# Attention-weighted sums in two bursts of sixteen matmuls in place of four of eight, in a four-layer graph network on Trainium2

## What was changed

Within a set the sums of key blocks 0, 1, 2, 3 were issued in iterations 13, 14, 15, 16 (counted from the set's first tile). Now iteration 13 issues blocks 0 and 1, and iteration 15 blocks 2 and 3. For the last set of a stream it was 12, 13, 14, 15 and becomes 12 and 13. The matmuls, their operands and their order among themselves are the same; they stand behind the scores and transposes of their iteration, as before.

```diff
 def outputs_at(i):
     for p in range(SETS):
-        if 0 <= (k := i - SET_TILES * p - (13 if p < SETS - 1 else 12)) < NB:
-            return p, k
+        first, every = (13, 2) if p < SETS - 1 else (12, 1)
+        n, r = divmod(i - SET_TILES * p - first, every)
+        if r == 0 and 0 <= n < NB // 2:
+            return p, (2 * n, 2 * n + 1)
     return None
...
                         if outputs_at(i):
-                            p, k = outputs_at(i)
+                            p, ks = outputs_at(i)
                             s, g, b, _ = tile_of(SET_TILES * p)
-                            if k == 0:
+                            if ks[0] == 0:
...
-                            for j in range(GH):
-                                h = g * GH + j
-                                last = pe.matmul(OUT_T[j * HD:(j + 1) * HD, b * P:(b + 2) * P],
-                                                 VN[s][:, k, h * HD:(h + 1) * HD], PT[:, p % 2, j, k, :],
-                                                 start=k == 0, stop=k == NB - 1)
-                            if k == NB - 1:
+                            for k in ks:
+                                for j in range(GH):
+                                    h = g * GH + j
+                                    last = pe.matmul(OUT_T[j * HD:(j + 1) * HD, b * P:(b + 2) * P],
+                                                     VN[s][:, k, h * HD:(h + 1) * HD], PT[:, p % 2, j, k, :],
+                                                     start=k == 0, stop=k == NB - 1)
+                            if ks[-1] == NB - 1:
                                 last.then_inc(*pe_av.step(p))
```

## The program it belongs to

```python
q = split_heads(x @ Wq + bq)
k = split_heads(x @ Wk + bk)
v = split_heads(x @ Wv + bv)
scores = einsum('bhqd,bhkd->bhqk', q, k) / sqrt(32)
scores = where(adj[:, None] > 0, scores, NEG)
attn = softmax(scores, axis=-1)
out = einsum('bhqk,bhkd->bhqd', attn, v)        # the weighted sums
out = out.transpose(0, 2, 1, 3).reshape(b, n, 256)
x = layernorm(x + out @ Wo + bo)
```

## Where the time went without the edit

| | |
|---|---|
| device time, median of 3 runs | 516.12 us (513.25 to 516.63) |
| profiled execution | 510.7 us, span 508.8 us |
| TensorE / VectorE / ScalarE busy, whole span | 89% / 71% / 60% |
| the same in 320 to 340 us, inside the second stream | 19.66 / 17.05 / 18.76 us of 20 |
| granted TensorE clock, whole span (mean) / 320 to 340 us | 0.978 / 1.00 |
| chain that ended last, share on TensorE | 68% |
| weighted sums (L950) | 40.4 us busy, 512 matmuls |
| transposes (L918) / scores (L907) | 79.9 / 62.8 us busy |
| first bursts of two neighbouring sets (330.25 and 339.41 us) | 9.16 us apart |

### Profiler output for the unedited kernel

The page is one execution under the profiler, slowest core; times in us unless marked ns, Lnnn a source line. Parts: engine busy times, 40 slices in busy tenths (PEclk is TensorE's granted clock), DMA queues, the critical chain, the costliest instruction groups (busy, mean ns, idle before and its releaser), DMA issues.

```text
span 508.8 us, 8330 instructions; the slowest of 8 cores (505.1 to 508.8 us)
## 1 busy us (share of the span) xinstructions
PE 452.9 (89%) x2962; PEld 356.6 (70%) x2962; DVE 361.4 (71%) x820; ACT 304.1 (60%) x621; POOL 116.9 (23%) x105
## 2 busy tenths in 40 slices
PE   7658999898899999999998799999789989999990
PEld 6645665566788876989876556666578867889880
DVE  2659878666659665677868987887665974658876
ACT  5148989775365335547565798997444423655642
POOL 1000201002455630110326500000249540001101
PEclk9959999899999999999999999999999999999996
DMA  8889889978600200005188476910700000000002
GB/s 209 266 251 250 209 215 251 234 210 245 209 0 2 62 2 0 1 2 185 26 220 225 123 219 163 260 53 1 227 2 1 1 0 1 1 0 2 0 1 82
DMA packets 31352, 56.12 MB, mean 110 GB/s; under 512 B 2176, under 2 KB 12416, under 8 KB 31232
## 3 DMA queue, kind: packets, MB, share of 16 engines
q1 hardware_dynamic: 31312, 55.60, 40.4%
HBM read 44.06 MB, written 15.73 MB: 117 GB/s over the span
## 4 chain that ended last, share of the span: by engine, by line
PE 68%; DVE 14%; ACT 5%; issue 5%; DMA 4%; SPq 1%; POOL 1%; POOLq 0%; DVEq 0%; ACTq 0%
PE bank L780 11%; PE bank L918 10%; PE bank L757 9%; PE bank L907 7%; PE bank L950 6%; PE bank L736 6%; PE bank L721 3%; PE bank L739 3%; PE bank L680 3%; PE bank L838 2%; DVE xn L1344 2%; PE bank L852 2%; DVE masked L1516 2%; PE bank L802 2%; DMA stk<-qk_parts 2%
## 5 line engine op out<-in xcount | busy, mean ns | idle before, releaser
L1516 DVE CUSTOM_DVE_ANT_0 masked<-bank,mask 128x512 f32<-128x512 f32 x128 | 85.6, 686 | 33.7 <-PE bank L907 32.0
L1170 ACT ACTIVATE probs<-masked,nmax 128x512 f32<-128x512 f32 x128 | 91.9, 719 | 29.4 <-DVE nmax L1516 29.3
L918 PE MATMUL bank<-ident,probs 128*128 128x128 f32 x512 | 79.9, 280 | 6.6 <-ACT probs L1170 2.8
L918 PEld LDWEIGHTS bank<-ident,probs 128*128 128x128 f32 x512 | 61.8, 143 | 26.1 <-issue 14.1
L907 PE MATMUL bank<-stk 128*128 128x512 f32 x128 | 62.8, 495 | 13.0 <-DMA stk<-qk_parts 7.9
L1405 DVE TENSOR_TENSOR hid_lo<-hid_z_cat,hid_hi 128x512 fp32r<-128x512 f32 x48 | 38.0, 795 | 39.3 <-ACT hid_z_cat L1080 31.0
L1162 ACT ACTIVATE pT<-bank 128x512 f32<-128x512 f32 x80 | 46.9, 586 | 8.3 <-PE bank L918 7.0
L907 PEld LDWEIGHTS bank<-stk 128*128 128x128 f32 x128 | 25.0, 197 | 35.8 <-issue 20.9
L1693 POOL TENSOR_SCALAR ve<-mv 128x4 f32<-128x4 f32 x16 | 3.9, 246 | 170.8 <-DVE mv L1331 170.5
L950 PE MATMUL bank<-pT,vn 128*32 128x256 f32 x512 | 40.4, 393 | 2.7 <-DVE ag L1556 2.7
L1072 ACT ACTIVATE hid_hi<-hid_z_cat,vectors 128x512 fp32r<-128x512 f32 x32 | 23.2, 724 | 32.3 <-PE bank L780 31.6
(11 more groups left out here) (167 smaller groups left out, 1061.8 us busy)
## 6 DMA issues: line engine op xcount, KB each, us to landing
stk<-qk_parts SPq DMA_DIRECT2D x64, 256.0 KB, 6.8
qk_parts<-pT SPq DMA_DIRECT2D x8, 512.0 KB, 8.0
qk_parts<-adjT_raw SPq DMA_DIRECT2D x8, 512.0 KB, 5.5
adjT_raw<-in_adj_turned SPq DMA_DIRECT2D x4, 1024.0 KB, 11.5
v_lo<-whole_V SPq DMA_DIRECT2D x4, 1024.0 KB, 12.2
probs<-in_adj SPq DMA_DIRECT2D x2, 1024.0 KB, 12.6
pT<-in_adj SPq DMA_DIRECT2D x2, 1024.0 KB, 12.5
res<-in_x SPq DMA_DIRECT2D x4, 512.0 KB, 9.6
```

The lines of the kernel that those rows point to most:

```text
L918: last = pe.transpose(bank[:, k * P:(k + 1) * P], PR[:, t % PROBS, k * P:(k + 1) * P], ident[:, :])
L1170: act.activation(PR[:, i % PROBS, :], SM[:, i % MASKED, :], ACT.Exp, scale=-1.0, bias=NMAX[:, i % MASKED:i % MASKED + 1], accum_out=RS[:, ...
L1516: dve.tensor_tensor_reduce(SM[:, i % MASKED, :], banks[4 + i % SCORE_BANKS][:, :], MASK[s][:, b, :], -float(HD) ** -0.5, 3.0e38, ALU.add, ...
```

## Timing with the edit

The edit saved 0.77% of the run time.

The changed kernel takes 510.34 us (median of 10 runs), the kernel before 513.9 us (10 runs, some in later rounds beside it); the ratio is 0.9923, 95% interval 0.9894 to 0.9953. That is 0.8% less, about 4.0 us (2.4 to 5.4).

What follows compares the result with a forecast made beforehand. It took TensorE to bound the attention streams: 28 pairs of bursts at 0.26 us gave at most 7.3 us, of which 0.7, 5.1 us, would arrive. 516.1 - 5.1 = 511.0 us, between 507.5 and 515.5.

Steps and rivals of the forecast that it cites:

- What the time comes from: Attention streams, TensorE: joining each pair of bursts removes one turn to the 32-column form and back, at most 7.3 us.
- The size of a turn: TensorE in the attention streams: 0.19 us lost around a burst plus 0.07 us between bursts, 0.26 us a pair.
- ScalarE takes a part back: Attention sets: ScalarE needs about 8.3 us of a set's 9.16, so not all of the 7.3 us arrives.
- the bound: Both attention streams: 28 pairs of bursts at 0.26 us each, at most 7.3 us; 0.7 taken, 5.1 us.
- the rival of the forecast: Attention streams: long bursts empty VectorE and ScalarE queues, TensorE waits some 0.5 us; 522.8 us; slower by over 1%, 0.07.
- The last set of each stream: End of each attention stream: bursts already back to back, almost nothing gained; the other seven sets have two pairs each.

## Afterwards

### Why the prediction was right in the total and wrong in three of its terms

**What the time comes from: right, and it is the main cause.** The forecast was that each pair of bursts made into one saves a turn of TensorE between the 32-column form and the full width. With the bursts of weighted sums issued two by two an ordinary set of eight tiles takes 8.62 us instead of 9.16, and the kernel 0.8% less. With four bursts kept and only moved one iteration earlier, so that the sums are done as early as in the changed kernel, it takes 9.27 us and the kernel 0.5% more than before. So it is the number of bursts and not where they stand; what a turn costs is read from the rows of the chain of waits, in the next paragraph.

**The size of a turn: too small.** I put it at 0.07 us for the joined burst and 0.19 us for the score behind it, 0.26 us a pair. Inside the stream sixteen matmuls take 1.00 us, where two bursts of eight took 2 x 0.57, so the first term is 0.14 us; my 0.07 came from a burst at the end of a stream that follows a wait and takes 1.07, where the next one takes 1.00. The score costs 0.43 us behind a burst and 0.23 us elsewhere: 0.20 us, as forecast. Two pairs a set make 0.68 us, and the four transposes behind the first of them are 0.10 us shorter (0.54 to 0.44), for which no run shows the reason. The set with the projections of queries and keys between its tiles fell by just that, 0.81 us (11.81 to 11.00).

**ScalarE takes a part back: right in kind.** I let 0.7 of the bound arrive. Of 0.8 us that TensorE gives up, 0.54 arrive in an ordinary set. ScalarE went from 8.66 to 9.09 busy us in 9.16, and 2.7 us of each set's chain now run over its exponentials and copies. With all thirty-two matmuls in one burst TensorE has less to do again (1.86 us for 2 x 1.00), but the set takes 9.00 us: now the long burst starves ScalarE. That is the rival of the forecast, that a long burst empties the queues of VectorE and ScalarE so that TensorE must wait. It is real: with sixteen matmuls in a burst it takes a third of the saving, with thirty-two it costs more than the longer burst saves.

**The last set of each stream: missed.** The forecast counted two pairs in each of seven sets a stream. Between the seventh and the eighth nothing was won in either stream (8.99 and 8.98 us in the second): there the chain runs over VectorE's mask, copies and layer norm statistics, and TensorE, waiting for VectorE before the last weighted sums, now waits 1.86 us where it waited 1.35. The set with an output projection gave 0.24 us.

**A stop in the first stream: missed, and the largest of the three.** In the first of the two attention streams TensorE stands still at 91 us, ahead of the score of tile 48. That tile opens the last group of sixteen, and the program waits there until eight DMA reloads have brought the group's queries and keys from HBM. The forecast has no term for it: it took the whole bound to lie in TensorE's own work. In the kernel before the stop cost 0.6 us in the mean of the cores, in the changed kernel 2.1 us (4.1 on one of them), because TensorE came there 1.7 us earlier and the reloads landed no earlier: the last one between 92.6 and 94.7 us on the cores that wait, in both kernels. In all eight traces together 26 of 64 cores wait there, and each goes on 0.09 us after the last reload has landed.

What moves the landing moves the stop. With the adjacency load and two copies of weights held back until tile 50 the stop was 1.33 us in the mean and ended 1.9 us earlier. With a load of W2 put behind the reloads, so that they begin before 77 us and the last lands at 87.6 us in place of 92.1 in the mean, the stop was gone (0.07 us). With the stop gone from both kernels the change shortens TensorE's program by 5.3 us, without that by 3.0. Of these 2.3 us the stop itself is 1.5; the rest fits the lower clock behind a long stop, told in the last section, but was not measured apart.

**The sum.** A bound of 7.3 us times 0.7 gave 5.1 us, 511.0 us. The saving of a pair was larger than priced (0.34 us, not 0.26), and two losses were left out, the last set and the wait for the reloads; that they cancelled so nearly is luck. 510.34 us were measured, 0.77% under the kernel before, which is 4.0 us (2.4 to 5.4); the absolute figure came near also because later runs of the kernel before were faster (513.9 us) than the three that the forecast started from (516.12 us). Of the three outcomes, faster by over 1% had been given 0.50 and within 1%, which came, 0.43. On two cores of the changed kernel, the slowest one among them, the stretch behind the second stream is 1.5 us longer than on core 2. That is the clock again: behind a wait of 2.0 us the granted clock was 0.83 over 360 to 370 us on core 0, and eight matmuls took 3.08 us there, where core 2 at 1.00 takes 2.08. Why it fell there stays open.

### What to carry to other kernels

Matmuls that use the array in another form belong together: count the changes of form, and read the price of one from the first full-width matmul behind such a burst against the same matmul elsewhere. Join bursts until the engines that TensorE feeds begin to starve, which a distance between equal stages shows at once (9.16, 8.62, 9.00 us for eight, sixteen, thirty-two). And when a change speeds up an engine, look for stops that end at the same time in both traces: what is won ahead of them is lost there. The chain of waits may name nothing for such a stop; then read in the program what the engine waits for at that place, and compare the end of the stop with the landing of those transfers, on every core. Here the two lie 0.09 us apart each time, and bringing the transfers forward gave back what the change had lost.

### What the runs showed of the hardware

- A full-width fp32r score matmul of 512 columns stands 0.43 us long in the chain behind the 32-column matmuls and 0.23 us behind full-width fp32 transposes. Both kinds of matmul ahead of it are fp32, so the change of data type is the same and the 0.20 us go with the form of the array. The Trainium skill, "TensorEngine Tiling (Array Packing)", Key Properties, says that changing the tiling mode drains TensorE; this trace agrees in so far as the first matmul behind such a change takes 0.20 us more.
- A matmul that waits for a DMA load starts 0.09 us after the last landing that the profile records: the same on all 26 cores that wait ahead of tile 48.
- A stop can also slow what follows it. On core 6 of the changed kernel, which stood for 4.06 us, TensorE's granted clock was 0.66 of full speed over 90 to 100 us, a mean of stretches at its levels 2.4 and 1.2 GHz, and four transposes took 0.85 us where they take 0.44. On its cores 0, 3 and 5 (stops of 2.70, 3.20 and 2.57 us) it was 0.83. The length of the stop does not settle it: core 3 of the kernel before stood for 1.93 us and fell to 0.83, core 2 of the changed kernel stood for 2.39 us and stayed at 1.00. On the four slowed cores of the changed kernel the fifth and sixth sets lie 0.75 to 1.9 us further apart than the stop and an undisturbed set of 8.9 us account for. The rows, changed kernel, core 6, then the kernel before, core 3 (columns as in the busy times above):

```profile
90.00:100.00 10.00, 5.94 (x29) 4.80 (x22) 4.79 (x16) 5.46 (x15) 0.00 (x0) 0.66 1.23 271
```

```profile
90.00:100.00 10.00, 8.07 (x55) 5.71 (x59) 6.40 (x20) 7.39 (x19) 0.00 (x0) 0.83 1.32 272
```
